# Attention and experts in one kernel: projection weights loaded earlier, four rotation products on another engine, chosen weights stored sooner

### What does this kernel compute?

```python
def layer(x):                                   # x: 32 x 256 x 128, float32
    xn = layernorm(x)
    q, k, v = xn @ Wq.T + bq, xn @ Wk.T + bk, xn @ Wv.T + bv     # 16 heads of 8
    q, k = q * cos + rotate_half(q) * sin, k * cos + rotate_half(k) * sin
    attn = softmax(q @ k.T / sqrt(8)) @ v
    scores = sigmoid(xn @ router_weight.T)       # 32 experts
    # two of four groups by their two best (score + bias), then the best 4 experts of those;
    # w = 2.5 * chosen scores / their sum
    mixed = sum(w[e] * (silu(xn @ gate_w[e].T) * (xn @ up_w[e].T)) @ down_w[e].T for e in chosen)
    shared = (silu(xn @ shared_gate_w.T) * (xn @ shared_up_w.T)) @ shared_down_w.T
    return x + attn @ Wo.T + bo + mixed + shared
```

### What does the change do?

Three things. SyncE issues the load of the projection weights right behind the tokens and the head of the table, without a wait; the rest of the table (rotation tables and small constants) moves from ScalarE's queue to SyncE's, once the second piece of tokens has landed, and the loads of the experts are issued only when the projection weights have landed. In steps 0 to 3 VectorE reads the projected column of the second tile, adds the bias and multiplies by its table in one instruction (`rope_second`); before, ScalarE read it with the bias (`keep_late`) and GpSimd multiplied (`rope_late`), and GpSimd keeps the addition alone. SyncE stores the chosen weights of a tile ahead of the maxima of the same step.

```diff
--- before.py
+++ after.py
@@ -441,8 +441,10 @@
             for n in range(NTB // QB // 2):
                 sp.dma_start(x_all[:, n * QB:(n + 1) * QB, :], x[:, n * QB:(n + 1) * QB, :]).then_inc(x_in[n], 16)
             sp.dma_start(tab[:, 0:C_HEAD], table[:, 0:C_HEAD]).then_inc(id_in, 16)
-            sp.wait_ge(x_in[0], 16)
             sp.dma_start(wa_raw[:, :], attn_w).then_inc(wa_in, 16)
+            sp.wait_ge(x_in[1], 16)
+            sp.dma_start(tab[:, C_HEAD:C_END], table[:, C_HEAD:C_END]).then_inc(tab_in, 16)
+            sp.wait_ge(wa_in, 16)
             load_experts(0)
             sp.dma_start(rbias[:, :], router_b.rearrange("(a c) -> a c", a=1).broadcast_to([P, E])).then_inc(rbias_in, 16)
             load_experts(1)
@@ -452,18 +454,18 @@
 
             spreads = 0
             for s in STEPS:
+                for i in range(NT):
+                    if s == TURN_WEIGHTS[i] + 1:
+                        keep_weights(i)
                 for n in turned_at(s):
                     put_max(n)
                 if s == 1:
                     sp.wait_ge(stack_kept, 2)
                     sp.dma_start(raw(K4[MROW:P:QUAD, :, T:2 * T]), raw(K4[MROW:P:QUAD, :, 0:T])).then_inc(k_ones, 16)
-                for i in range(NT):
-                    if s == TURN_WEIGHTS[i] + 1:
-                        keep_weights(i)
-                        if i == 0:
-                            for w in range(WIDE_SLOTS):
-                                spread(w)
-                            spreads = WIDE_SLOTS
+                if s == TURN_WEIGHTS[0] + 1:
+                    for w in range(WIDE_SLOTS):
+                        spread(w)
+                    spreads = WIDE_SLOTS
                 done = sum(1 for m in range(MU) if 0 <= weigh_step[m] < s)
                 while spreads < NT * PAIRS // 2 and 2 * (spreads - WIDE_SLOTS + 1) <= done and s > TURN_WEIGHTS[2 * spreads // PAIRS] + 1:
                     spread(spreads)
@@ -771,16 +773,11 @@
             def round_qk(i, n):
 
                 if i:
-                    act.wait_ge(turned, 3 * (n + 1))
+                    act.wait_ge(turned, n + 1)
                     act.wait_ge(stack_done, 2 * (n + 1))
                 else:
                     act.wait_ge(sum_done, n + 1)
                 act.activation(qk1[:, n, :], late[:, 2 * n, :] if i else ropea[:, n, :], ACT.Copy).then_inc(qk1_done, 1)
-
-            def keep_late(col):
-
-                act.wait_ge(proj_done, 4 + col + 1)
-                act.activation(late[:, col, :], YB[:, :], ACT.Identity, bias=bias[:, col:col + 1]).then_inc(late_done, 1)
 
             def keep_stack(n):
 
@@ -865,11 +862,9 @@
 
             for n in range(NTB // QB // 2, NTB // QB):
                 act.dma_start(x_all[:, n * QB:(n + 1) * QB, :], x[:, n * QB:(n + 1) * QB, :]).then_inc(x_in[n], 16)
+            act.dma_start(bias[:, :], biases).then_inc(bias_in, 16)
             act.wait_ge(eps_set, 1)
             act.activation(unused[:, 0:1], eps[:, :], ACT.Sqrt)
-            act.wait_ge(x_in[NTB // QB // 2], 16)
-            act.dma_start(tab[:, C_HEAD:C_END], table[:, C_HEAD:C_END]).then_inc(tab_in, 16)
-            act.dma_start(bias[:, :], biases).then_inc(bias_in, 16)
             act.wait_ge(var_done, 1)
             act.activation(tmpb[:, :], var[:, :], ACT.Sqrt, bias=eps[:, :]).then_inc(std_done, 1)
             act.wait_ge(wa_in, 16)
@@ -896,8 +891,6 @@
                     keep_stack(s + 2)
                 if s == -1:
                     values_out(1)
-                if 0 <= s < 4:
-                    keep_late(s)
                 for kind, n in uses_gate(s):
                     if kind == "w":
 
@@ -941,11 +934,7 @@
 
             def rope_late(n):
 
-                for k, tabl in enumerate((cos, sin)):
-                    pool.wait_ge(late_done, 2 * n + k + 1)
-                    place = tiled(late[:, 2 * n + k, :])
-                    pool.tensor_tensor(place, place, tabl, ALU.mult).then_inc(turned, 1)
-                pool.wait_ge(turned, 3 * n + 2)
+                pool.wait_ge(late_done, 2 * n + 2)
                 pool.tensor_tensor(late[:, 2 * n, :], late[:, 2 * n, :], late[:, 2 * n + 1, :], ALU.add).then_inc(turned, 1)
 
             def weigh_chosen(i):
@@ -1001,8 +990,6 @@
                     split_expert(e)
                 for n in range(2):
                     if s == 2 * n + 1:
-                        if n == 0:
-                            pool.wait_ge(tab_in, 16)
                         rope_late(n)
                     if s == LATE_REST[n]:
                         rest_qk(1, n)
@@ -1042,6 +1029,11 @@
                     v.scalar_tensor_tensor(tiled(prod), tiled(MSB[:, col, :]), bias[:, col:col + 1], tabl, ALU.add, ALU.mult).then_inc(rope_done, 1)
                 v.wait_ge(rope_done, 2 * (n + 1))
                 v.tensor_tensor(ropea[:, n, :], MSB[:, 2 * n + 1, :], ropea[:, n, :], ALU.add).then_inc(sum_done, 1)
+
+            def rope_second(col):
+
+                v.wait_ge(proj_done, 4 + col + 1)
+                v.scalar_tensor_tensor(tiled(late[:, col, :]), tiled(YB[:, :]), bias[:, col:col + 1], sin if col % 2 else cos, ALU.add, ALU.mult).then_inc(late_done, 1)
 
             def open_route(i):
 
@@ -1237,6 +1229,8 @@
                     divide(n)
                 if s >= 0 and m is not None:
                     times_up(m)
+                if 0 <= s < 4:
+                    rope_second(s)
                 if s == ROUTE_LATE["open"]:
                     open_route(1)
                 if s == ROUTE_LATE["eight"]:
```

### What does the profiler show before the change?

How to read it: one execution, slowest core, us unless ns; L and a number is a source line. 1 busy time by engine, 2 the same in 40 slices (tenths; PEclk the granted TensorE clock), 3 DMA queues, 4 the chain that set the end, 5 groups by cost and what they waited for, 6 DMA issues and landing times.

```text
span 160.4 us, 3727 instructions; the slowest of 8 cores (156.3 to 160.4 us)
## 1 busy us (share of the span) xinstructions
PE 145.4 (91%) x973; PEld 91.6 (57%) x973; DVE 115.7 (72%) x271; ACT 94.9 (59%) x166; POOL 103.1 (64%) x106
## 2 busy tenths in 40 slices
PE   5839999989887987989989999999999999999992
PEld 4616866756452535346545675766667575666551
DVE  0743878796699988987978869687887969545312
ACT  3036479755683343377675757687474755657621
POOL 2203363639999981665677686999868586877600
PEclk9995799999999999999999999999999999999999
DMA  5679900000795888738305315041441515000001
GB/s 132 109 243 301 349 32 14 0 0 19 196 240 174 233 176 277 197 79 210 84 7 131 94 42 130 2 131 19 117 117 21 145 56 131 5 0 0 0 4 65
DMA packets 8167, 17.20 MB, mean 107 GB/s; under 512 B 2052, under 2 KB 3332, under 8 KB 8020
## 3 DMA queue, kind: packets, MB, share of 16 engines
q1 hardware_dynamic: 7572, 16.41, 37.6%
q10 hardware_dynamic: 576, 0.56, 1.4%
HBM read 14.63 MB, written 2.23 MB: 105 GB/s over the span
## 4 chain that ended last, share of the span: by engine, by line
PE 64%; DVE 14%; issue 8%; DMA 6%; ACT 4%; POOL 1%; DVEq 1%; ACTq 0%; POOLq 0%; SPq 0%
PE MB L631 8%; PE UB L492 6%; PE MSB L611 6%; DVE MX L1134 5%; PE GB L492 5%; DMA wa_raw<-attn_w 4%; PE UB L494 4%; PE GB L494 4%; PE GB L493 4%; PE UB L493 4%; PE YB L492 4%; PE YB L494 4%; PE YB L493 4%; PE MB L637 2%; DMA x_all<-x 2%
## 5 line engine op out<-in xcount | busy, mean ns | idle before, releaser
L976 POOL TENSOR_TENSOR chain<-chain,WB 128x512 f32<-128x512 f32 x32 | 40.9, 1284 | 13.0 <-DVE chain L1180 12.6
L1134 DVE TENSOR_REDUCE MX<-MSB 128x4 fp32r<-128x1024 f32 x32 | 39.0, 1218 | 1.6 <-PE MSB L611 1.6
L819 ACT ACTIVATE PT<-MSB 128x1024 f32<-128x1024 f32 x32 | 32.7, 1021 | 9.7 <-PE MSB L616 9.7
L835 ACT ACTIVATE chain<-GB 128x512 f32<-128x512 f32 x27 | 16.1, 597 | 26.8 <-PE GB L494 26.8
L1170 DVE SCALAR_TENSOR_TENSOR chain<-chain,GB 128x512 f32<-128x512 f32 x27 | 18.5, 685 | 14.0 <-ACT chain L835 14.0
L611 PE MATMUL MSB<-K,Q 24*128 24x256 f32 x128 | 16.1, 324 | 5.2 <-DVE MX L1134 3.3
L611 PEld LDWEIGHTS MSB<-K,Q 24*128 24x128 f32 x128 | 10.0, 183 | 18.5 <-issue 18.5
L1180 DVE SCALAR_TENSOR_TENSOR chain<-chain,UB 128x512 f32<-128x512 f32 x27 | 18.5, 687 | 1.9 <-PE UB L494 1.9
L971 POOL TENSOR_TENSOR qk<-chain,qk 128x512 fp32r<-128x512 f32 x14 | 18.1, 1292 | 2.4 <-ACT qk L855 2.3
L631 PE MATMUL MB<-PT,V 128*9 128x256 f32 x256 | 16.8, 380 | 0.3 <-ACT PT L819 0.3
L492 PE MATMUL UB<-xs,wm 128*128 128x512 f32 x34 | 16.4, 483 | 0.5 <-DVE chain L1177 0.4
(11 more groups left out here) (175 smaller groups left out, 283.3 us busy)
## 6 DMA issues: line engine op xcount, KB each, us to landing
WB<-wide SPq DMA_DIRECT2D x32, 256.0 KB, 4.3
stage<-moe_w SPq DMA_DIRECT2D x2, 768.0 KB, 13.5
spill<-qk SPq DMA_DIRECT2D x6, 256.0 KB, 4.6
wd<-moe_w SPq DMA_DIRECT2D x1, 1088.0 KB, 13.5
Q<-NM SPq DMA_DIRECT2D x64, 1.0 KB
K<-spill SPq DMA_DIRECT2D x4, 192.0 KB
Q<-spill SPq DMA_DIRECT2D x4, 192.0 KB
WB<-moe_w SPq DMA_DIRECT2D x1, 640.0 KB, 9.4
```

What stands on the lines that cost most here:

```text
L819: act.activation(PT[:, u % 2, hp, :], MSB[:, 2:4, :].rearrange("p e c -> p (e c)"), ACT.Exp, scale=1.0 / float(np.sqrt(np.float32(HD)))).t ...
L976: pool.tensor_tensor(chain[:, m % CHAIN, :], chain[:, m % CHAIN, :], WB[:, wide_slot(m), routed_rank[m] % 2, :], ALU.mult).then_inc(c_done, 1)
L1134: v.tensor_reduce(place, MSB[:, 0:2, :].rearrange("p e (q c) -> p e q c", q=QB), AX.X, ALU.max, negate=True).then_inc(mx_used, 1)
```

### What were the times without the change?

| | before |
|---|---|
| time, median of 3 runs | 161.74 us (161.07 to 163.57) |
| time of the profiled execution | 161.99 us |
| its span on the slowest core, core 7 | 160.4 us |
| spans of cores 0, 2, 4, 6 | 156.7, 156.8, 156.3, 156.6 us |
| spans of cores 1, 3, 5, 7 | 160.2, 159.4, 159.5, 160.4 us |
| busy on core 7: TensorE, VectorE, GpSimd, ScalarE | 145.4, 115.7, 103.1, 94.9 us |
| ScalarE's wait for the projection weights, core 4 and core 7 | 0.6 and 2.9 us |
| TensorE busy from 8 to 12 us, core 4 and core 7 | 3.60 and 1.40 us |
| granted clock from 12 to 16 us, core 4 and core 7 | 1.00 and 0.50 |
| start of ScalarE's first normalisation, core 7 | 11.39 us |
| a 128x512 projection matmul of core 7 on its chain of waits, before and after 18.3 us | 0.43 and 0.23 us |
| VectorE's idle ahead of its first sum of the routing weights (31.56) and of the first `chain` product with `GB` (43.19) | 0.67 us each |
| four reads of `YB` by ScalarE (L783), mean | 0.69 us each |
| four products with the tables by GpSimd (L947), mean | 1.09 us each |

### Faster or slower?

Change in run time: -1.2%.

| | before | after |
|---|---|---|
| time, median | 162.66 us (161.07 to 164.07, 4 runs) | 159.51 us (159.42 to 159.53, 4 runs) |
| ratio (see below) | 1 | 0.988 (95% interval 0.985 to 0.992) |
| profiled execution: time, span of slowest core | 161.99, 160.4 us | 159.53, 157.7 us |
| spans of the 8 cores | 156.3 to 160.4 us | 155.9 to 157.7 us |
| busy on the slowest core: TensorE, VectorE, GpSimd, ScalarE | 145.4, 115.7, 103.1, 94.9 us | 143.7, 118.0, 99.1, 92.6 us |

The kernel is 1.2% faster, some 1.9 us. Two of the four runs before, 163.57 and 164.07 us, fell in a slower state, as some runs of several kernels here did; such runs are left out of all ratios, so the change is compared with 161.07 and 161.74 us. Forecast were 158.4 us, a gain of 3.3 us. The time is inside the range of 157.0 to 160.4 us; the gain was put too large.

The account below looks back on a forecast made before the run. The slowest core sets the end, odd cores being held in their first 20 us by late projection weights and a slowed TensorE. 161.7 - 4.1 + 0.4 is 158.0, plus 0.4 for odd cores staying behind: 158.4 us, range 157.0 to 160.4.

Parts of the forecast that it names:

- That step of the prediction: Head: projection weights, issued near 2.4 us, land everywhere by about 8; ScalarE's normalisation starts near 9.0 instead of 11.39.
- the 1.5 us booked for it: TensorE's projection: with the gap closed, a dozen matmuls take 0.23 instead of 0.43 us each, 1.5 us more gained.
- That is core 7 becoming core 4: 4.1 us: Whole span: core 7 (160.4 us) gains 4.1 us; the slowest core lands near the even cores' 156.5 us.
- the start and the clock, 2.4 and 1.5 us: Core 7's head: 2.4 us from the earlier normalisation, 1.5 us from faster projection matmuls, together equated with 4.1 us.
- early weights crowd the tokens: Head loads, part of the strongest opposing case: the projection gains nothing; with late experts and VectorE's 3.0 us, 162.5 us.
- The other fear: Same opposing case: held-back experts land after 14 us and the first expert waits; 162.5 us, no gain.
- the charge of 0.4 us: VectorE, steps 0 to 3: four products add 3.0 us; waits total 3.0 but lie partly elsewhere, so 0.4 us lost.
- lie beside the path, as forecast: Work taken off ScalarE (2.8 us) and GpSimd (4.3 us) lies beside the path; no term in the sum.
- It spoke of the table: Head: the rotation table, held back, is needed only by VectorE's first rotation product at 15.47 us.

### Why the forecast of 158.4 us was too far, and what made the gain

In this section the head is the stretch from the start to VectorE's first maxima of the scores. Shift is the last of the tokens' statistics; it and the rounded projection weights are what ScalarE's first normalisation waits for.

**What made the gain: the loads alone.** With the new order of loads and nothing else the kernel took 0.987 of the time before (0.981 to 0.993), the whole change 0.988 (0.985 to 0.992), and with the products and stores alone 0.9987 (0.9953 to 1.0021). The 336 KB of projection weights had been in flight together with 640 KB of experts, the next expert loads behind these and 288 KB of table; on the slowest core ScalarE waited 2.90 us for them and rounded them at 10.72 us. Now they are rounded at 7.9 to 8.2 us on every core, and five of the eight no longer wait for them. That step of the prediction held on core 7, time and place: it expected the weights on every core by about 8 us and the normalisation near 9.0, and the normalisation went from 11.39 to 9.06 us.

**The clock came back, but the 1.5 us booked for it did not.** TensorE of that core idled from 9.7 to 12.0 us and then ran at 1.2 GHz until 18.1 (timeline of core 7 before):

```profile
9.36 0.30 PE L506 MATMUL GB<-tab,chain 128*128 128x128 f32 x1 [0.26 <-DVE chain L1031]
12.01 0.87 PE L506 MATMUL GB<-tab,chain 128*128 128x128 f32 x3 [2.36 <-ACT chain L765]
```

After the change the granted clock is 1.00 from 12 to 16 us and a projection matmul takes 0.23 and not 0.43 us. The Trainium skill ("TensorE: Matmul & The Clock Gate", Part 1) says that the clock is gated by how busy the array has been; on core 7 the trace agrees: the fall followed the gap of 2.4 us, and without the gap there was none. The length of one gap does not decide it, though: with the new loads alone core 0 lost its clock after standing 0.97 us at most between 8 and 12 us, and with the products and stores alone core 4 lost it after 0.89 us at most, while core 7 of that run stood 1.24 us and kept it.

The prediction took 0.20 us off each of a dozen matmuls and wrote 1.5 us, though twelve times 0.20 is 2.4; eight of them ran slow, 1.6 us. But not even this reaches the steps. On core 7, from the kernel before to the one after, the second tile's rounded tokens came 3.8 us earlier (17.57 to 13.76) and the first maxima 3.0 us (29.07 to 26.06), and 2.3 of both are the earlier start: some 0.7 us is left for the clock. With five idle matmuls put in to keep the clock, and the weights still late, 1.7 us were won up to the second tile's rounding and 0.9 up to the first maxima. VectorE is why: from its first rotation product to the first maxima it took 13.60 us on core 7 before, at the low clock, 13.41 after, and 13.42 with the idle matmuls. Its rotation and routing run nearly back to back there, and their lengths don't hang on TensorE's clock.

**The step that failed: "That is core 7 becoming core 4: 4.1 us", so that the slowest core lands near the 156.5 us of the four cores that kept their clock.** The prediction took the 4.1 us between core 7 and core 4 for the price of the late weights. Three things were wrong with it. First, 0.94 us of the 4.1 stood in shift already (8.78 on core 7, 7.84 on core 4): the tokens had landed later, and loading the weights earlier doesn't change that. Without it 3.1 to 3.2 us are left, and 3.1 is what core 7 gained. Second, that the start and the clock, 2.4 and 1.5 us, came near 4.1 was a coincidence: between the two cores 3.24 us stood in the start of the normalisation (11.39 and 8.15), 0.62 from there to the first maxima, where the clock tells, and 0.2 behind them. Third, the four quickest cores of one execution were taken for what a slowest core needs. The 27 executions of the kernel before that the experiments were compared with show how it is: 54 of their 216 cores had a mean clock under 0.99, two in an execution on average and not always the odd ones, with a median span of 159.7 us; the other 162 had a median of 157.6, but the slowest of those in an execution had 158.2. By these spans an estimate of what curing the late weights and the fallen clock could give is the way from 160.0 (the median of the slowest core) to 158.2, so 1.8 us and not 4.1. After the change none of 32 cores fell, and the slowest had a median of 157.65: 0.5 us more. Three executions of the kernel before, in which no core fell, took 159.78, 160.74 and 160.85 us. The new kernel lies below all three, with times of 159.42 to 159.53 where they had spread from 159.78 to 162.39.

**What bounds the head now.** The slowest core of the profile after is an even one whose tokens came late, core 0: shift at 9.29 us, before 8.04, and the first maxima 17.25 later (17.2 to 17.7 on the eight cores). The worst shift before was 8.84. The prediction feared that early weights crowd the tokens, and the worst token did come later; but with the weights issued only after the first tokens had landed, one core had its shift at 9.82, and with the idle matmuls put into the kernel before, its loads untouched, one had it at 9.34. Over all profiles the latest shift was 8.84, 8.92 and 9.34 us with the old order of loads and 9.21 to 9.82 in the five with a new one. So the crowding is not excluded and not shown. It stays open what delays the tokens; a core-to-core scatter of at least 1.0 us is in every profile. The Trainium skill ("HBM Reference", Specifications) says that two cores of a domain share its bandwidth; no run here shows whether a neighbour took it, since every run used all eight cores. The other fear, that the held-back experts land too late, hardly came true: on three cores ScalarE stood 0.16 to 0.26 us for the first of them, near 14 us, and on five not at all.

**VectorE's four products: the charge of 0.4 us was not needed.** VectorE's idle times of 1.06, 0.57 and two of 0.67 us in those steps took up all 3.0 us. From first to sixth maxima it is 14.3 to 14.4 us on every core after, and before 14.2 to 14.7. The opposite hope has no support either: ScalarE's 2.8 and GpSimd's 4.4 us saved lie beside the path, as forecast. There is one small cost outside the spans: time less span of the slowest core had medians of 1.83 to 1.88 us in the five kernels with the new products and stores, and 1.53 to 1.55 in the three without. Its cause was not looked for; it about offsets the 0.25 us that the spans gain with the products and stores alone (159.75 against 160.0 us, medians of the slowest core), a difference that is itself within the scatter.

**What the prediction didn't see.** It spoke of the table and left out the biases, 3 KB, which the first rotation product also reads. In the old order they stood behind the table and landed 9.4 us after their issue at 4.72, at 14.1 us, while the rotation now starts at 12.65. With the projection weights early and everything else left as it was, VectorE stood up to 2.4 us for the biases (at most 1.8 of it after its projection was there), and no gain was left: ratio 1.000 (0.995 to 1.005). With the biases alone put first it was 0.994 (0.990 to 0.998), and two cores stood 1.95 and 1.32 us for the table. These intervals overlap, so the waits are shown and their price is not. Nor was the early issue of the weights needed: held to the first tokens as before, with the experts behind them, the kernel took 0.990 (0.983 to 0.996). Either measure brings the weights: rounded at 7.1 to 8.8 us when issued late with the experts held, and at 7.3 to 8.7 when issued early with nothing held. Holding the experts back is what also brought the table in time.

The sum, rebuilt in the medians of the slowest core's span: 160.0, less 1.8 for the cores that no longer have late weights and a fallen clock, less 0.5 whose cause is not shown, is 157.7; with 1.8 us of time beyond the span 159.5. The kernel before is 160.0 and 1.55, so 161.6.

### What carries over to other kernels?

Before the gap between two cores is booked as a gain, cut it at the first mark that the change doesn't touch (here shift: 0.94 of 4.1 us), and take for the target the slowest of the cores without the fault over several executions, not the quickest of a single profile. When a load is moved ahead, list every small load that the sped-up instructions also wait for, with its landing time: with 3 KB of biases left behind 288 KB of table no gain was measured. Work handed to a busy engine was free here, where its waits in those steps added up to as much, and relief of the engines beside the path was worth nothing.

### What was not expected of the hardware?

- How long a transfer takes depended on what was issued behind it, and on the core: 336 KB with experts and table following took 3.7 to 6.6 us over the eight cores of one execution, and 2.7 to 4.2 us with the experts held.
- A load of 3 KB took 7.2 to 9.4 us behind a table in its queue with other traffic beside it, and 4.7 to 5.5 us right behind the tokens in the changed kernel.
- A gap of 2.4 us on TensorE was followed by 6 us at 1.2 GHz, and which cores lost their clock changed from one execution to the next: none to four of eight. The gap need not be long: the clock also fell on cores that had stood 0.89 and 0.97 us at most from 8 us on, and held on one that had stood 1.24 us.
